# A mixture of experts whose hidden rows are turned by a transposing transfer, two tiles ahead of layer 2

## The chip, the cores and the metric

The kernel runs on one core of a Trainium2 chip. The metric is the device time of one execution in microseconds (us); the median of three runs of the kernel before is 546.21 us (545.89 to 548.42).

## What is computed

A block of cross attention (16 heads, 64 context tokens) on x of shape 4 x 512 x 256, followed by a mixture of 8 experts of which each token takes two. The part that matters here is the mixture:

```python
flat = x.reshape(-1, d)                                   # 2048 tokens x 256
probs = softmax(flat @ gate_W)                            # 8 experts
topk_w, topk_idx = top_k(probs, 2);  topk_w /= topk_w.sum()
out = 0.5 * gelu(flat @ shared_W + shared_b)
for e in range(8):
    h = gelu(flat @ W1[e] + b1[e])                        # 256 -> 1024
    out = out + combine[:, e:e + 1] * (h @ W2[e] + b2[e]) # 1024 -> 256
out = layernorm(out) * gamma + beta
```

## The kernel before, in words

Stages: preparation of the attention's products; attention over 16 tiles of 128 tokens, while the experts' weights are loaded and split into a high and a low fp16 part that stay in SBUF; routing, which sorts the 4096 choices by expert into at most MTILES = 39 tiles of 128 rows of one expert each (unused rows point to padding); the mixture over these 39 tiles; a last stage that normalises and writes.

The mixture runs `mix(g, u)` on every engine with i = 2g + u, and each engine works through its own list in that order. Steps 0 to 3 and those from 36 on are written out, the others run in a loop of four steps a turn. The semaphores do the rest. In step i:

- TensorE turns the hidden rows of tile i-1 (L1326: 8 blocks of 128x128 fp32, from `h32` in SBUF to PSUM banks 2 and 3), multiplies layer 1 of tile i (L1336: 12 matmuls of 512 columns into banks 0 and 1), turns the input rows of tile i+1 (L1305), and multiplies layer 2 of tile i-1 (L1348 and L1352: 8 + 8 matmuls into bank 4, with `g16` as the stationary operand).
- VectorE writes the row numbers of tile i+2 for the gather (L989), copies layer 1's result from PSUM to `h32` (L1026, two halves), takes the low part of the input rows of tile i+1 (L994), adds b2 to layer 2's result of tile i-1 and weighs it (L1036, L1038, L1040, L1043), and then takes the low part of the hidden values of tile i (L1015, two halves).
- ScalarE takes the high part of the input rows (L715), applies gelu with b1 as a bias per partition to the turned values (L741, 8 calls of 128x128) and writes their high fp16 part (L746, two halves).
- GpSimd gathers the rows of tile i+2 from DRAM (L537) and adds the rows of tile i-1 onto the accumulator in DRAM (L562, an indirect DMA with an add). An add waits for the landing of the one before it. In the steps 0 to 3 it also adds beta to a quarter of X (L566).
- SyncE issues nothing in the mixture; it waits for the last adds and then loads the accumulator for the last stage.

b1 reaches SBUF with the unturned rows early, is turned once by TensorE (L1284) and copied to `b1T` (L729). The first gathers come after VectorE has written the table of rows; the expert of each tile (`etile`, L1001 to L1004) follows them.

## Time and profile before

| What | Value |
|---|---|
| median of 3 runs | 546.21 us |
| the profiled execution's own span | 547.5 us |
| TensorE busy | 473.6 us, 86% |
| VectorE busy | 344.3 us, 63% |
| ScalarE busy | 303.9 us, 56% |
| GpSimd busy | 273.2 us, 50% |
| mixture, about | 230 us to 511 us of the span |

The page gives the busy time of each engine, the span in 40 equal slices with busy tenths, the granted clock of TensorE and the share of the DMA engines, the chain of work that ended last, and the costliest groups of instructions. PE is TensorE, PEld its weight loads, DVE VectorE, ACT ScalarE, POOL GpSimd, SP SyncE; L1326 is line 1326 of the kernel before. All numbers below come from one profiled execution.

### The profile page before, as it was taken

How to read it: one execution, taken by the hardware profiler on the slowest of the kernel's cores; microseconds unless marked ns; L12 is line 12 of the kernel's file. 1: busy time of each engine (PE TensorE's matmuls, PEld its weight loads, DVE VectorE, ACT ScalarE, POOL GpSimd, SP SyncE). 2: the span in 40 equal slices, each digit the busy share in tenths (PEclk: the TensorE clock that was granted, in tenths of full speed). 3: DMA queues.
4: the chain of work that ended last, by engine and by line, in shares of the span. 5: the costliest groups of instructions: out<-in, count | busy, mean ns of one | idle time of the engine just before them, and what ended most of it. 6: DMA issues, size and time to landing. Idle time of an engine off the chain costs nothing.

```text
span 547.5 us, 10374 instructions
## 1 busy us (share of the span) xinstructions
PE 473.6 (86%) x2544; PEld 305.0 (56%) x2545; DVE 344.3 (63%) x768; ACT 303.9 (56%) x689; POOL 273.2 (50%) x250
## 2 busy tenths in 40 slices
PE   5898889999999989888699999999999999998200
PEld 4686557767777755444355555555556555555000
DVE  0785747767777359546766666666666666666284
ACT  1797776766767645134445656555555565555040
POOL 4557776776778638234533343333344333342163
PEclk9999989999999975788889999999999999999655
DMA  7943323223323433141212222222222222222432
GB/s 252 363 151 122 115 96 116 94 87 109 103 86 102 132 119 115 57 136 19 31 31 38 38 38 38 40 40 44 38 38 38 40 47 38 38 40 25 116 114 92
DMA packets 35259, 46.23 MB, mean 84 GB/s; under 512 B 3297, under 2 KB 30754, under 8 KB 35106
## 3 DMA queue, kind: packets, MB, share of 16 engines
q1 hardware_dynamic: 26064, 33.82, 18.6%
q0 software_dynamic: 7536, 10.36, 11.8%
q10 hardware_dynamic: 1634, 1.75, 1.1%
q8 instruction: 12, 0.20, 0.1%
q14 instruction: 13, 0.11, 0.1%
HBM read 32.29 MB, written 11.53 MB: 80 GB/s over the span
## 4 chain that ended last, share of the span: by engine, by line
PE 66%; DVE 12%; DMA 6%; issue 5%; ACT 5%; POOL 4%; POOLq 0%; ACTq 0%; SPq 0%; DVEq 0%
PE PS L1336 16%; PE PS L1348 13%; PE PS L1251 9%; PE PS L1352 7%; PE PS L1326 7%; PE PS L1207 4%; DVE AT L1015 2%; DMA stage<-L_ffn_W 2%; PE PS L1211 2%; PE PS L1227 2%; PE PS L1125 2%; DVE AT L972 2%; PE PS L1305 1%; POOL WE L294 1%; DMA AT<-xn_rows,gslot 1%
## 5 line engine op out<-in xcount | busy, mean ns | idle before, releaser
L741 ACT ACTIVATE AT<-PS,b1T 128x128 f32<-128x128 f32 x312 | 88.6, 366 | 105.8 <-PE PS L1326 105.7
L1015 DVE SCALAR_TENSOR_TENSOR AT<-AT 128x512 f16<-128x512 f32 x78 | 64.9, 836 | 79.8 <-ACT AT L746 79.8
L1348 PE MATMUL PS<-WE,AT 128*128 x312 | 109.7, 395 | 3.2 <-ACT AT L746 2.3
L562 POOL DMA_INDIRECT acc_rows<-AT,sslot x39 | 62.7, 1607 | 94.7 <-DVE AT L1043 94.7
L1336 PE MATMUL PS<-WE,R 128*128 x468 | 108.7, 382 | 0.0
L1352 PE MATMUL PS<-WE,AT 128*128 x312 | 88.0, 282 | 7.4 <-DVE AT L1015 7.3
L537 POOL DMA_INDIRECT AT<-xn_rows,gslot x39 | 38.7, 993 | 86.1 <-DVE gslot L989 76.2
L294 POOL TENSOR_TENSOR WE<-stage,WE 128x1024 f16<-128x1024 f32 (+1 forms) x32 | 69.7, 2182 | 23.2 <-ACT stage L287 22.6
L1336 PEld LDWEIGHTS PS<-WE,R 128*128 128x128 f16 x468 | 46.1, 99 | 47.9 <-issue 1.9
L1251 PE MATMUL PS<-WE,AT 128*128 128x256 f32 (+1 forms) x256 | 60.1, 389 | 0.0
L1026 DVE COPY AT<-PS 128x512 f32<-128x512 f32 x78 | 50.0, 681 | 5.4 <-PE PS L1336 5.4
L1251 PEld LDWEIGHTS PS<-WE,AT 128*128 128x128 f32 x256 | 48.5, 195 | 6.8 <-ACT AT L670 0.2
L1348 PEld LDWEIGHTS PS<-WE,AT 128*128 128x128 f16 x312 | 31.4, 101 | 36.4 <-issue 9.9
L746 ACT ACTIVATE AT<-AT 128x512 f16<-128x512 f32 x78 | 49.1, 629 | 2.5
L1326 PE MATMUL PS<-ident,AT 128*128 128x128 f32 x312 | 42.1, 277 | 2.9 <-issue 2.7
L1326 PEld LDWEIGHTS PS<-ident,AT 128*128 128x128 f32 x312 | 34.0, 141 | 14.2 <-issue 12.7
L1352 PEld LDWEIGHTS PS<-WE,AT 128*128 128x128 f16 x312 | 31.4, 101 | 16.9 <-DVE AT L1015 9.7
L486 POOL TENSOR_TENSOR AT<-AT,rinv 128x512 f32<-128x512 f32 x32 | 32.7, 1045 | 14.0 <-DVE rinv L883 14.0
L286 ACT ACTIVATE WE<-stage 128x1024 f16<-128x1024 f32 (+1 forms) x32 | 33.7, 1053 | 6.9 <-DMA stage<-L_ffn_W 6.8
L1207 PE MATMUL PS<-WE,BUF 128*128 128x512 f16 (+1 forms) x128 | 32.8, 378 | 1.7 <-ACT BUF L607 0.9
L287 ACT ACTIVATE stage<-stage 128x1024 f32<-128x1024 f32 x32 | 33.5, 1048 | 0.0
L862 DVE TENSOR_REDUCE mx<-PS 128x8 f32<-128x512 f32 x32 | 22.1, 689 | 16.2 <-PE PS L1211 15.6
(166 smaller groups left out, 695.7 us busy)
## 6 DMA issues: line engine op xcount, KB each, us to landing
stage<-L_ffn_W SPq DMA_DIRECT2D x30, 512.0 KB, 3.5
X<-x SPq DMA_DIRECT2D x4, 512.0 KB, 12.7
xn_rows<-BUF SPq DMA_DIRECT2D x16, 128.0 KB, 1.7
XR<-BUF SPq DMA_DIRECT2D x16, 128.0 KB, 2.0
acc_rows<-XR SPq DMA_DIRECT2D x4, 512.0 KB, 3.3
AT<-acc_rows SPq DMA_DIRECT2D x4, 512.0 KB, 5.7
out<-X SPq DMA_DIRECT2D x4, 512.0 KB, 2.9
WE<-L_xattn_Wk SPq DMA_DIRECT2D x2, 512.0 KB, 7.0
```

The costliest lines, as they stand in the source:

```text
L294: pool.tensor_tensor(at(W16[:, :, 1, :], k), stage[:, s, :], at(W16[:, :, 0, :], k), ALU.subtract).then_inc(pool_lo, 1)
L562: pool.indirect_dma_start(acc_dram, bass.IndirectOffsetOnAxis(ap=scol[s], axis=0), ys[:, s, :], None, compute_op=ALU.add).then_inc(sc[s], 16)
L741: m = act.activation(g32[:, j, :], PS[:, 2 + h, P * (j % 4):P * (j % 4 + 1)], ACT.Gelu, bias=b1T[:, bass.ds(e * HC + j, 1)], scale=1 / W_S ...
L746: act.activation(g16[:, 0, 4 * h:4 * h + 4, :].rearrange("p j n -> p (j n)"), g32[:, 4 * h:4 * h + 4, :].rearrange("p j n -> p (j n)"), AC ...
L1015: dve.scalar_tensor_tensor(g16[:, 1, part, :].rearrange("p j n -> p (j n)"), g32[:, part, :].rearrange("p j n -> p (j n)"), H_SCALE, g16[: ...
L1026: dve.tensor_copy(h32[:, BANK * h:BANK * (h + 1)], PS[:, h, :]).then_inc(h_ready, 1)
L1207: pe.matmul(S_ps[h], xnT16[u][:, HIGH, c, :], a, start=(c == 0 and w == HIGH), stop=False)
L1251: m = pe.matmul(O_ps, PT[:, v, j, :], at(VO[:, :, j, :], b), start=(j == 0), stop=(j == JC - 1))
L1326: m = pe.transpose(PS[:, 2 + h, P * j:P * (j + 1)], h32[:, c0:c0 + P], ident[:, :])
L1336: m = pe.matmul(PS[:, h, :], xsT16[:, a, c, :], wp, start=(n == 0 and a == HIGH), stop=(n == 3))
L1348: pe.matmul(PS[:, 4, :].rearrange("p (a n) -> p a n", a=2), g16[:, HIGH, j, :], w, start=(j == 0), stop=False, skip_group_check=True)
L1352: m = pe.matmul(PS[:, 4, 0:D], g16[:, LOW, j, :], w[:, 0, :], start=False, stop=(j == HC - 1), skip_group_check=True)
```

## The change

The hidden rows are no longer turned by TensorE. VectorE adds b1 and the scale while it takes layer 1's result from PSUM, so the bias now lies along the free dimension and each of the 128 partitions needs its expert's whole row of b1: GpSimd gathers it for every tile from DRAM (`gather_bias`, 128 rows of 4 KB into `b1r[u]`) by row numbers that VectorE writes beside the token numbers. ScalarE applies gelu to `h32` in two calls of 512 columns and writes the high part; VectorE writes the low part; both go as rows to `g_rows[u]`, which lies in the weights' staging buffer. SyncE then issues one transposing transfer per tile (`turn`), which turns both parts, 128 rows of 2048 fp16 values, into `gT[u]`. Layer 2 reads `gT[u]` and runs in the step of the tile after next (MIX_LAG = 2), as do the adding of b2, the weighing and the accumulation; the loop over the steps becomes one step longer. Layer 1 alternates between PSUM banks 0, 1 and 2, 3. The table of experts is made for 128 partitions and ahead of the first gathers. The one-time turning of b1 goes. Semaphores, and declarations that only follow from this, are left out below.

```diff
@@ -97,9 +97,9 @@
-        g16 = AT[:, 0:1024].bitcast(f16).rearrange("p (a j n) -> p a j n", a=2, j=HC)
+        b1r = [AT[:, 0:1024], AT[:, 2048:3072]]
         h32 = AT[:, 1024:2048]
-        g32 = AT[:, 2048:3072].rearrange("p (j n) -> p j n", j=HC)
+        g_rows = [stage[:, s, :].bitcast(f16).rearrange("p (a n) -> p a n", a=2) for s in range(2)]
@@ -114,7 +114,9 @@
...
-        cmp = BUF[0:1, 640:640 + MTILES * EXPERTS].rearrange("p (m e) -> p m e", e=EXPERTS)
+        cmp = BUF[:, 640:640 + MTILES * EXPERTS].rearrange("p (m e) -> p m e", e=EXPERTS)
+        gT = [BUF[:, 1024 * s:1024 * (s + 1)].bitcast(f16).rearrange("p (a j n) -> p a j n", a=2, j=HC)
+              for s in range(2)]
@@ -353,6 +355,7 @@
         M_PEEL_END = 36
+        MIX_LAG = 2
@@ -361,7 +364,7 @@
                     step(2 * pair + n, 1)
-            for i in range(M_PEEL_END, MTILES + 1):
+            for i in range(M_PEEL_END, MTILES + MIX_LAG):
@@ -412,6 +415,20 @@
                          .rearrange("p (e n) -> p e n", e=EXPERTS)).then_inc(ld_b2, 16)
...
+            def turn(g, u):
+                i = 2 * g + u
+                if not isinstance(i, int) or i < MTILES:
+                    wait(sp, gl_ready, 2 * i + 2)
+                    alone(sp, g, sp_waits)
+                    wait(sp, y_mm, i - 1)
+                    alone(sp, g, sp_waits)
+                    sp.dma_start_transpose(out=gT[u][:, :, :, :].rearrange("p a j n -> p (a j) n"),
+                                           in_=g_rows[u][:, :, :].rearrange("p a n -> p (a n)")
+                                           ).then_inc(turned[u], 16)
...
+            mixture_steps(sp, turn)
@@ -537,8 +554,17 @@
+            def gather_bias(g, u):
+                i = 2 * g + u
+                wait(pool, h_ready, 2 * i - 2)
+                alone(pool, g, pool_waits)
+                pool.indirect_dma_start(b1r[u], None, b1, bass.IndirectOffsetOnAxis(ap=ecol[u], axis=0)
+                                        ).then_inc(ld_b1r[u], 16)
...
             gather(0, 1)
+            gather_bias(0, 0)
+            gather_bias(0, 1)
@@ -553,14 +579,15 @@
                     gather(g + 1, u)
-                if not static or i >= 1:
-                    s = 1 - u
-                    wait(pool, y_ready, i)
...
-                    wait(pool, sc[u], 16 * g)
+                if not static or i >= MIX_LAG:
+                    wait(pool, y_ready, i - MIX_LAG + 1)
...
+                    wait(pool, sc[1 - u], 16 * (g - 1 + u))
                     alone(pool, g, pool_waits)
-                    pool.indirect_dma_start(acc_dram, bass.IndirectOffsetOnAxis(ap=scol[s], axis=0), ys[:, s, :],
-                                            None, compute_op=ALU.add).then_inc(sc[s], 16)
+                    pool.indirect_dma_start(acc_dram, bass.IndirectOffsetOnAxis(ap=scol[u], axis=0), ys[:, u, :],
+                                            None, compute_op=ALU.add).then_inc(sc[u], 16)
+                if not static or i + 2 < MTILES:
+                    gather_bias(g + 1, u)
@@ -724,31 +750,20 @@
                     last_high(1 + t // 4)
-                if t == 11:
-                    act.wait_ge(b1_mm, 1)
-                    act.activation(b1T[:, :], PS[:, 5, 0:EXPERTS * HC], ACT.Copy).then_inc(b1_ready, 1)
-            act.wait_ge(b1_ready, 1)
-            act.wait_ge(etile_ready, 1)
...
                 def hidden(h):
-                    wait(act, hT_mm, 2 * i + h + 1)
-                    wait(act, gl_ready, 2 * i - 2 + h + 1)
-                    for j in range(4 * h, 4 * h + 4):
-                        m = act.activation(g32[:, j, :], PS[:, 2 + h, P * (j % 4):P * (j % 4 + 1)], ACT.Gelu,
-                                           bias=b1T[:, bass.ds(e * HC + j, 1)], scale=1 / W_SCALE)
-                    m.then_inc(gelu_done, 1)
+                    part = slice(BANK * h, BANK * (h + 1))
+                    wait(act, h_ready, 2 * i + h + 1)
+                    act.activation(h32[:, part], h32[:, part], ACT.Gelu).then_inc(gelu_done, 1)
                     wait(act, gelu_done, 2 * i + h + 1)
-                    wait(act, y_mm, i)
-                    act.activation(g16[:, 0, 4 * h:4 * h + 4, :].rearrange("p j n -> p (j n)"),
-                                   g32[:, 4 * h:4 * h + 4, :].rearrange("p j n -> p (j n)"), ACT.Copy,
-                                   scale=H_SCALE).then_inc(gh_ready, 1)
...
-                if not static or i < MTILES:
-                    e = act.value_load(col(etile, i), min_val=0, max_val=EXPERTS - 1)
+                    wait(act, turned[u], 16 * g)
+                    act.activation(g_rows[u][:, 0, part], h32[:, part], ACT.Copy, scale=H_SCALE
+                                   ).then_inc(gh_ready, 1)
@@ -986,7 +1001,8 @@
                 wait(dve, ga[s], 16 * r)
-                dve.tensor_copy(gcol[s], col(gidx, i)).then_inc(gi_ready, 1)
+                wait(dve, ld_b1r[s], 16 * r)
+                dve.tensor_copy(gslot[:, s, :], at(src_rows, i)).then_inc(gi_ready, 1)
@@ -994,15 +1010,16 @@
+            ME = [P, MTILES, EXPERTS]
+            link(dve.tensor_tensor(cmp[:, :, :], iota_m[:, :].unsqueeze(2).to_broadcast(ME),
+                                   first.unsqueeze(1).to_broadcast(ME), ALU.is_ge))
+            link(dve.tensor_reduce(etf[:, :], cmp[:, :, :], AX, ALU.add))
+            link(dve.tensor_scalar(src_rows[:, :, 1], etf[:, :], -1.0, None, ALU.add))
+            dve.tensor_scalar(etile[:, :], etf[0:1, :], -1.0, None, ALU.add).then_inc(etile_ready, 1)
+            dve.wait_ge(etile_ready, 1)
...
-            ME = [1, MTILES, EXPERTS]
-            link(dve.tensor_tensor(cmp[:, :, :], iota_m[0:1, :].unsqueeze(2).to_broadcast(ME),
-                                   first[0:1, :].unsqueeze(1).to_broadcast(ME), ALU.is_ge))
-            link(dve.tensor_reduce(etf[:, :], cmp[:, :, :], AX, ALU.add))
-            dve.tensor_scalar(etile[:, :], etf[:, :], -1.0, None, ALU.add).then_inc(etile_ready, 1)
-            dve.wait_ge(etile_ready, 1)
@@ -1011,36 +1028,37 @@
                     wait(dve, gh_ready, 2 * i + h + 1)
-                    part = slice(4 * h, 4 * h + 4)
-                    dve.scalar_tensor_tensor(g16[:, 1, part, :].rearrange("p j n -> p (j n)"),
-                                             g32[:, part, :].rearrange("p j n -> p (j n)"), H_SCALE,
-                                             g16[:, 0, part, :].rearrange("p j n -> p (j n)"), ALU.mult,
-                                             ALU.subtract).then_inc(gl_ready, 1)
+                    part = slice(BANK * h, BANK * (h + 1))
+                    dve.scalar_tensor_tensor(g_rows[u][:, 1, part], h32[:, part], H_SCALE, g_rows[u][:, 0, part],
+                                             ALU.mult, ALU.subtract).then_inc(gl_ready, 1)
...
                 if not static or i < MTILES:
+                    wait(dve, ld_b1r[u], 16 * (g + 1))
                     for h in range(2):
+                        part = slice(BANK * h, BANK * (h + 1))
                         wait(dve, h_mm, 2 * i + h + 1)
-                        wait(dve, hT_mm, 2 * i - 2 + h + 1)
-                        dve.tensor_copy(h32[:, BANK * h:BANK * (h + 1)], PS[:, h, :]).then_inc(h_ready, 1)
+                        wait(dve, gl_ready, 2 * i - 2 + h + 1)
+                        dve.scalar_tensor_tensor(h32[:, part], PS[:, 2 * u + h, :], 1 / W_SCALE, b1r[u][:, part],
+                                                 ALU.mult, ALU.add).then_inc(h_ready, 1)
...
                     rows_low(i + 1)
-                if not static or i >= 1:
-                    s = 1 - u
-                    e = dve.value_load(col(etile, i - 1), min_val=0, max_val=EXPERTS - 1)
-                    if static and i == 1:
+                if not static or i >= MIX_LAG:
+                    s, k = u, i - MIX_LAG
+                    e = dve.value_load(col(etile, k), min_val=0, max_val=EXPERTS - 1)
+                    if static and k == 0:
                         dve.wait_ge(ld_b2, 16)
-                    wait(dve, y_mm, i)
-                    wait(dve, sc[s], 16 * (g - s))
+                    wait(dve, y_mm, k + 1)
+                    wait(dve, sc[s], 16 * (g - 1))
...
                                              ALU.mult, ALU.add).then_inc(y1_ready, 1)
-                    dve.tensor_copy(scol[s], col(sidx, i - 1))
-                    wait(dve, y1_ready, i)
+                    dve.tensor_copy(scol[s], col(sidx, k))
+                    wait(dve, y1_ready, k + 1)
...
                                              ALU.mult, ALU.add).then_inc(yb_ready, 1)
-                    wait(dve, yb_ready, i)
-                    dve.tensor_scalar(ys[:, s, :], ys[:, s, :], col(tab[:, 1, :], i - 1), None, ALU.mult
+                    wait(dve, yb_ready, k + 1)
+                    dve.tensor_scalar(ys[:, s, :], ys[:, s, :], col(tab[:, 1, :], k), None, ALU.mult
@@ -1317,39 +1331,29 @@
                     pe.wait_ge(z_gelu, TILES)
-                if not static or i >= 1:
-                    for h in range(2):
-                        wait(pe, h_ready, 2 * i - 2 + h + 1)
-                        wait(pe, gelu_done, 2 * i - 4 + h + 1)
-                        for j in range(4):
-                            c0 = BANK * h + P * j
-                            m = pe.transpose(PS[:, 2 + h, P * j:P * (j + 1)], h32[:, c0:c0 + P], ident[:, :])
-                        m.then_inc(hT_mm, 1)
...
                     for h in range(2):
-                        wait(pe, h_ready, 2 * i - 2 + h + 1)
+                        wait(pe, h_ready, 2 * i - 4 + h + 1)
...
                             for a in ((HIGH, LOW) if w == HIGH else (HIGH,)):
-                                m = pe.matmul(PS[:, h, :], xsT16[:, a, c, :], wp, start=(n == 0 and a == HIGH),
+                                m = pe.matmul(PS[:, 2 * u + h, :], xsT16[:, a, c, :], wp, start=(n == 0 and a == HIGH),
...
                     transpose_rows(g + (u + 1) // 2, 1 - u)
-                if not static or i >= 1:
-                    e = pe.value_load(col(etile, i - 1), min_val=0, max_val=EXPERTS - 1)
-                    wait(pe, yb_ready, i - 1)
+                if not static or i >= MIX_LAG:
+                    k = i - MIX_LAG
+                    e = pe.value_load(col(etile, k), min_val=0, max_val=EXPERTS - 1)
+                    wait(pe, yb_ready, k)
+                    wait(pe, turned[u], 16 * g)
                     for j in range(HC):
-                        if j % 4 == 0:
-                            wait(pe, gh_ready, 2 * i - 2 + j // 4 + 1)
                         w = at4(W16e[:, :, DC + j // 4, :, D * (j % 4):D * (j % 4 + 1)], e)
-                        pe.matmul(PS[:, 4, :].rearrange("p (a n) -> p a n", a=2), g16[:, HIGH, j, :], w,
+                        pe.matmul(PS[:, 4, :].rearrange("p (a n) -> p a n", a=2), gT[u][:, HIGH, j, :], w,
                                   start=(j == 0), stop=False, skip_group_check=True)
-                        if j % 4 == 0:
-                            wait(pe, gl_ready, 2 * i - 2 + j // 4 + 1)
-                        m = pe.matmul(PS[:, 4, 0:D], g16[:, LOW, j, :], w[:, 0, :], start=False,
+                        m = pe.matmul(PS[:, 4, 0:D], gT[u][:, LOW, j, :], w[:, 0, :], start=False,
```

## Rows read from the trace of the kernel before

**Rows 1.** The page: busy tenths of TensorE in 40 slices, and its granted clock.
```profile
PE   5898889999999989888699999999999999998200
...
PEclk9999989999999975788889999999999999999655
```

**Rows 2.** Windows: stretch, then PE, PEld, DVE, ACT, POOL busy, clock, DMA share, GB/s.
```profile
247.00:278.00 31.00, 23.71 (x113) 12.72 (x111) 21.85 (x30) 11.43 (x33) 14.97 (x9) 0.83 0.15 25
292.00:496.00 204.00, 200.69 (x1183) 118.37 (x1181) 130.40 (x309) 118.40 (x341) 79.16 (x61) 1.00 0.25 40
```

**Rows 3.** Chain that ended last, whole span: start us, us, what.
```profile
292.18 0.87 PE PS L1326 x8
293.06 2.59 PE PS L1336 x12
...
495.94 0.87 PE PS L1326 x8
```

**Rows 4.** The same chain from 285 to 312 us: the rest of one step.
```profile
295.64 0.22 PE PS L1305 x2
...
298.46 0.42 issue
```

**Rows 5.** Groups by form, 292 to 496: busy us, mean ns | idle before, releaser.
```profile
L562 POOL DMA_INDIRECT acc_rows<-AT,sslot x31 | 49.4, 1594 | 62.0 <-DVE AT L1043 62.0
L1015 DVE SCALAR_TENSOR_TENSOR AT<-AT 128x512 f16<-128x512 f32 x62 | 42.9, 692 | 67.3 <-ACT AT L746 67.3
L1026 DVE COPY AT<-PS 128x512 f32<-128x512 f32 x62 | 39.7, 682 | 0.0
L746 ACT ACTIVATE AT<-AT 128x512 f16<-128x512 f32 x62 | 39.0, 629 | 2.0
...
L1326 PE MATMUL PS<-ident,AT 128*128 128x128 f32 x251 | 34.0, 278 | 2.7 <-issue 2.7
L537 POOL DMA_INDIRECT AT<-xn_rows,gslot x30 | 29.7, 991 | 59.9 <-DVE gslot L989 59.9
```

**Rows 6.** Timeline from 404 us: VectorE's block on layer 2's result, GpSimd after it.
```profile
403.77 0.42 DVE L1036 SCALAR_TENSOR_TENSOR AT<-PS,XR 128x256 f32<-128x256 f32 x1
...
404.80 0.35 DVE L1043 TENSOR_SCALAR AT<-AT,R 128x256 f32<-128x256 f32 x1
...
406.00 1.59 POOL L562 DMA_INDIRECT acc_rows<-AT,sslot  x1 [1.89 <-DVE AT L1043]
```

**Rows 7.** DMA issues of the whole span: KB each, median us to landing.
```profile
stage<-L_ffn_W SPq DMA_DIRECT2D x30, 512.0 KB, 3.5
xn_rows<-BUF SPq DMA_DIRECT2D x16, 128.0 KB, 1.7
...
AT<-xn_rows,gslot POOLq DMA_INDIRECT x39, 2.8
acc_rows<-AT,sslot POOLq DMA_INDIRECT x39, 3.8
```

**Rows 8.** The page, DMA queues: packets, MB, share of 16 engines' span.
```profile
q1 hardware_dynamic: 26064, 33.82, 18.6%
```

**Rows 9.** Timeline from 245 us: one of the four steps with L566.
```profile
249.42 4.54 DVE L1015 SCALAR_TENSOR_TENSOR AT<-AT 128x512 f16<-128x512 f32 x2 [0.93 <-ACT AT L746]
249.87 2.92 POOL L566 TENSOR_TENSOR X<-X,tbet 128x1024 f32<-128x1024 f32 x1
```

**Rows 10.** Timeline from 212 us: the table of experts before the mixture.
```profile
226.38 0.46 DVE L1001 TENSOR_TENSOR BUF<-iota_m,BUF 1x312 f32<-1x312 f32 x1
```

**Rows 11.** Timeline from 500 us: the last tile.
```profile
501.89 1.04 PE L1326 MATMUL PS<-ident,AT 128*128 128x128 f32 x8
...
504.69 0.39 PE L1348 MATMUL PS<-WE,AT 128*128 x1 [1.76 <-ACT AT L746]
...
507.10 0.63 PE L1348 MATMUL PS<-WE,AT 128*128 x1
...
510.29 0.35 DVE L1043 TENSOR_SCALAR AT<-AT,R 128x256 f32<-128x256 f32 x1
```

29 lines of the change are left out of this document (12 added, 17 removed).

## Prediction, written before the changed kernel was run

> **What bounds the kernel now.** I read the page first. TensorE's busy tenths stand at 8 or 9 nearly everywhere and its granted clock is low only around the routing and at the end [rows 1]. Then the windows: from 292 to 496 us TensorE is busy 200.7 of 204 us at full clock (2.4 GHz), VectorE 130, ScalarE 118, GpSimd 79 [rows 2]. There only what TensorE does itself counts. The chain agrees: it steps from the turning of the hidden rows (L1326) to layer 1 (L1336), to the turning of the input rows and to layer 2, and again to L1326, 31 steps from 292.18 to 495.94 us, 6.57 us each [rows 3]. One step is layer 1 2.59, the input rows 0.22, layer 2 from 295.86 to 298.46 = 2.60 [rows 4], and L1326 about 1.08 (34.0 us over 31 steps, less a little for the gaps between its rows [rows 5]): 6.5, and about 0.1 of issue on average. In the six steps ahead of 292 us another thing binds: the window from 247 to 278 us holds 113 matmuls, three steps of 38, so 10.4 us each [rows 2], since VectorE's L1015 takes 4.54 us for its two halves beside GpSimd's L566 instead of 2 x 0.69 [rows 5, 9].
>
> **What the change takes from TensorE.** L1326 goes. The same step without it is 2.59 + 0.22 + 2.60 + 0.1 = 5.5 us. If nothing took its place, 31 steps x 1.07 = 33 us would go, and that is the whole prize in the steady stretch.
>
> **VectorE and ScalarE stay covered.** L1026 becomes an operation with two sources on the same 128x512; L1015, which has two sources, takes 0.69 us against 0.68 [rows 5], so nothing is added. ScalarE's eight calls of L741 become two of 128x512, like L746 at 0.63 [rows 5]. To follow the cycle let E be the end of layer 2 in a step. VectorE then works 405.15 - 403.77 = 1.4 us on its result [rows 6], 1.4 on the two low halves, 1.3 to 1.4 on the two halves of the next tile (L1026) [rows 5], 0.4 on input rows, which have the 256 columns of L1036 [rows 6], and a small copy of row numbers: E + 4.7, less than the 5.5 after which the next layer 1 wants it. The low parts, and so the rows to be turned, are ready at E + 2.8 to 2.9. The one-time turning of b1 by TensorE was outside the chain; I give it nothing.
>
> **The transposing transfer: the term that decides.** Its data are ready at E + 2.9 and layer 2 of that tile would start at E + 5.5 + 2.8 = E + 8.3, so a latency L (SyncE's waits and issue, up to the landing) of 5.4 us is covered. Beyond that a cycle over two steps binds: 2.9 for VectorE, L, 2.6 for layer 2 gives two periods, T = (5.5 + L)/2. The same landing frees `g_rows` for ScalarE's copy of the tile after next, behind which its gelu of the other half is queued and VectorE's low part waits; that copy comes about E + 9.9, later than layer 2's need, so it isn't the first to feel a late transfer. SyncE has nothing behind its waits until the last stage. A late transfer gives back all of L1326 at T = 6.57, L = 7.6 us. The trace shows no such transfer, so I bound it. Below: a plain load of the same 512 KB lands 3.5 us after its issue [rows 7]. Above: if each of its 2048 pieces of 128 values (16 blocks x 128 rows) cost what a packet of queue 1 costs on average, 547.5 x 18.6% x 16 / 26064 = 62 ns [rows 8], the 16 engines would need 2048 x 62 / 16 = 7.9 us for a tile, and with the 1.7 us of a small store [rows 7] L would be 9.6. I take it nearer to the plain load, as the bytes are the same and the pieces are large parts of a packet, and add what it meets: the gathers and adds of a step hold the engines for 25% of 6.57 = 1.65 us [rows 2], and the new gather of b1, 512 KB at queue 1's 3.0 us per MB (101.8 us for 33.82 MB [rows 8]), for 1.6 us. 3.5 + 1.6 + 1.65 = 6.75 if it meets both whole, 5.1 to 5.4 if it meets neither or one; I take 6.4 to 6.5, T = 6.0. The DMA engines would then be held 1.65 + 1.6 + 1.6 = 4.9 of 6.0 us.
>
> The Trainium skill, "Advanced Engine Details and Errata", section X-Bar Transpose (TRN2), says that such transfers are as fast as regular ones, 350 to 400 GB/s; "DMA: Bandwidth & Descriptors" (Latency and other measured facts) has 261 GB/s for one kernel. An estimate from the latter is 2.0 us of data for a tile, which speaks for the low side. Nothing in the trace shows either.
>
> **The gather of b1 on GpSimd's queue.** It stands behind the add of tile i-2, and behind it stands the gather of rows i+3. Each of them takes 1.0 us of GpSimd (L537), the add 1.6 [rows 5], so 3.6 us and some gaps of 5.5: not full. But it lengthens a chain: E + 1.4, the add starts 0.85 later (405.15 to 406.00 [rows 6]), 1.6 for it, 1.0 for the gather of b1, two gaps of about 0.3, then the gather of rows, 2.8 to its landing [rows 7], 0.2 to turn them and 2.6 of layer 2 to the next E but one: 11.0, T = 5.5. If the rows also wait behind 1.6 us of b1's data, and the issue takes as long as an add's, 13.2, T = 6.6. I take 5.9, below the other chain. If the cover goes, this costs up to 0.6 us a step over mine. Beside it, gi_ready now also waits for b1's landing; the landing, some 4 us after issue, lies ahead of that wait.
>
> **Start, early steps, end.** The table of experts moves ahead of the first gathers. L1001 and its like, 0.46 [rows 10] for each of two and a small one more, delay the first gather and all behind it by about 1.3 us (128x312 instead of 1x312; L1026 with 128x512 takes 0.68 [rows 5], so the width costs little); bounds 0 and 2. In the four steps with L566 the slow L1015 no longer stands ahead of the next layer 2: VectorE's own cycle there is 4.5 + 1.4 + 1.3 + 0.4 + 0.5 of waits = 8.1 us against 10.4. I count -5 for the six early steps in all (-9 if all of it comes, +2 if the two gathers of 512 KB and the first turning are late). At the end the lag shows: now the last tile takes 510.6 - 501.9 = 8.7 us from its L1326 to its last result [rows 11]. Afterwards the last tile's rows must be turned with no other work beside it, and part of layer 2 runs at the 1.2 GHz that already shows there (0.63 us a matmul at 507.10, against the 0.39 at 504.69). From the last layer 1 on I count 16.5 to 19 instead of 12.4: +5 (+3 to +8).
>
> **The sum.** 31 x (6.0 - 6.57) = -17.7; +1.3; -5; +5: -16.4. From the profiled execution's 547.5 that is 531.1, and as the median of the runs lies 1.3 us under it, 530.
>
> **Rivals.**
> - Full gain: everything hides, T = 5.5: -33 + 1.3 - 5 + 5 gives 514; 509 with the best of the early steps. Against it: 1 us less time per step and twice the bytes on the DMA engines.
> - The transposing transfer is dear (the slower side). It decides from L = 7.6 us on. By the bound above, the latency alone gives T = 7.6, 578 us; but the engines' own 7.9 + 1.65 + 1.6 = 11.2 us a tile is the harder bound, 31 x 4.6 + 1 = +144, 690 us. TensorE would idle for part of each step, and the early steps, 76% busy, already show a mean clock of 0.83 [rows 2], so layer 2 in the cycle could run at 1.2 GHz too. For it: the transfer moves the same bytes in 2048 small pieces, and no row shows its kind. The Trainium skill, "VectorE: DVE Perf Modes" (The three transpose paths), puts a DMA transpose of one 128x128 block at 1309 ns; sixteen one after another would be 21 us a tile, an estimate far beyond this rival. No row here shows it. Were it so, the time would near 1000 us.
> - GpSimd's chain, or a crowd on the DMA engines, takes the place of L1326: T = 6.6 to 6.9, 547 to 558 us.
> - It lands within 0.5%: T = 6.43 to 6.6.
>
> **Chances and range.** Forecast, T = 5.6 to 6.4 (517 to 543): 0.42. Full gain (509 to 517): 0.10. Within 0.5%: 0.09. GpSimd's chain or the crowd: 0.10. Dear transfer: 0.29, half of it above 640. 0.5%, 2.7 us, is about what a measurement of this kernel can tell from no change. Faster 0.52, same 0.09, slower 0.39. The range must reach into the dear case until no more than 0.2 is left out: 511 to 650. The likeliest case's own is 517 to 541.
>
> **What would show it.** Right: no L1326; steps of 6.0 us in the mixture; a transposing transfer of 5 to 7 us to landing, with layer 2 waiting for it for half a microsecond or less per step; VectorE and ScalarE not the releasers; the DMA share near 0.8. Wrong: layer 2 waiting for the transfer for microseconds and a DMA share near 1 (dear transfer); TensorE's L1305 waiting for the gather of rows (GpSimd's chain); TensorE busy throughout (full gain). If SyncE itself is busy for most of a step issuing, that is a bound I haven't in the sum.

## The result and the profile after

The changed kernel takes 606.62 us (median of 4 runs, 604.61 to 609.08), the kernel before 547.32 beside it: ratio 1.107 (1.102 to 1.112). It is slower, where 530 us had been forecast. The profiled execution spans 607.3 us at a mean granted clock of 0.889; that of before 547.5. In ratios, executions over 1.5% longer than their kernel's shortest are left out: of the kernels below one of four of a3_bias_first, four of six of a4_act_bias with its profiled one, and one of ten of b4_pe_bias, of 1611 us.

The steps say where the 60 us are. A step runs from one tile's first matmul of layer 1 to the next tile's, read from the timeline of TensorE. The first six are the early steps, then come 32 steady ones, then the end, from the last layer 1 to the end of the span. The steady step is the mean of the first 30 of the 32, here and in the runs below.

| | first layer 1 at | six early steps | steady step | end |
|---|---|---|---|---|
| before | 233.9 | 51.8 | 6.60 | 50.8 |
| after | 235.2 | 44.3 | 8.58 | 53.5 |
| difference | +1.3 | -7.5 | 32 x 1.98 = +63 | +2.7 |

So the whole loss, and more, lies in the steady steps. The page of the kernel after: PE, granted clock and DMA share in 40 slices, the DMA queues, the chain of work by engine and line, and three of its groups.

```profile
PE   5897899999999896677788777777788777778400
...
PEclk9999999999999667888888888899988888899855
DMA  7933323333333416887667668877666678877443
...
q1 hardware_dynamic: 107184, 54.27, 37.1%
...
PE 35%; DMA 24%; issue 15%; DVE 12%; POOL 8%; ACT 4%; POOLq 1%; DVEq 1%; SPq 0%
DMA AT<-xn_rows,gslot 16%; PE PS L1354 9%; PE PS L1269 8%; PE PS L1356 4%; PE PS L1225 4%; DMA acc_rows<-AT,sslot 4%; POOL AT L561 3%; PE PS L1229 2%; PE PS L1245 2%; DMA stage<-L_ffn_W 2%; PE PS L1143 1%; DVE AT L987 1%; PE PS L1319 1%; DVE AT L1058 1%; POOL acc_rows L587 1%
...
L1354 PE MATMUL PS<-WE,BUF 128*128 x312 | 133.9, 460 | 17.7 <-issue 12.2
...
L1319 PE MATMUL PS<-ident,AT 128*128 128x128 f32 x78 | 16.5, 294 | 66.7 <-DMA AT<-xn_rows,gslot 66.7
...
L1043 DVE SCALAR_TENSOR_TENSOR AT<-PS,AT 128x512 f32<-128x512 f32 x78 | 50.2, 685 | 6.2 <-DMA AT<-L_ffn_b,gslot 3.0
```

Where TensorE stood at 9 [rows 1] it stands at 7 or 8, its clock has fallen to 0.8 or 0.9, and queue 1 holds 37.1% of the engines' span instead of 18.6% [rows 8]. The largest single line of the chain is the gather of input rows. The windows (busy time and count of PE, PEld, DVE, ACT, POOL, then clock, DMA share, GB/s) of an early stretch and a steady one:

```profile
247.00:278.00 31.00, 25.19 (x111) 11.95 (x109) 18.17 (x36) 9.93 (x19) 18.54 (x12) 0.83 0.68 153
310.00:500.00 190.00, 143.07 (x669) 71.19 (x668) 92.96 (x224) 60.20 (x110) 80.42 (x67) 0.90 0.71 152
```

A step now has 12 + 2 + 16 = 30 matmuls: 669 are 22.3 steps, 8.5 us each, of which TensorE works 6.4 at a clock of 0.90 [rows 2 for before]. Who waits for whom from 310 to 540 us (engine and line, releaser: us in total, times, longest), the two rows that matter for the path:

```profile
PE PS L1319 <- DMA AT<-xn_rows,gslot: 46.3, 13, 3.8
...
POOL acc_rows L587 <- DMA acc_rows<-AT,sslot: 31.5, 13, 2.5
```

The turning of the input rows (L1319) waits 13 times in 27 steps, every second step, up to 3.8 us. The rows of the transposing transfer (issue min/median/max in ns, its waiters, its time to landing):

```profile
L426 SPq DMA_TRANSPOSE BUF<-stage x39: 1761/2628/3299, 242.6 to 563.5; - x39
...
  PE PS L1354: 5.5, 3
...
DMA to landing us min/median/max: 5.2/5.5/9.2
```

The landing is counted from the start of SyncE's issue, which takes 2.6 of the 5.5 us. Layer 2 waited for it three times in the whole execution, 5.5 us in all. It is not what is late. The chain of the stretch from 378 to 402 us shows what is (start us, us, what):

```profile
379.81 0.45 POOL acc_rows L587
...
381.90 0.97 POOL AT L561
382.88 0.30 issue
383.18 5.84 DMA AT<-xn_rows,gslot
...
389.07 0.44 PE PS L1319 x2
389.51 0.54 issue
390.05 0.39 PE PS L1354
...
394.73 0.08 DVE AT L1054
...
396.96 0.45 POOL acc_rows L587
```

This is a closed cycle of 396.96 - 379.81 = 17.15 us, and it covers two steps, 8.6 each: an add on GpSimd's queue (2.1 until the next on the queue), the gather of b1 (1.3), the gather of rows for a tile (5.8 to its landing), its turning, up to the start of layer 2 (1.0), layer 2 of an earlier tile, which stands behind that turning on TensorE (4.7), VectorE's work on the result and the start of the next add (2.2). TensorE in the same stretch:

```profile
382.51 2.75 PE L1342 MATMUL PS<-WE,R 128*128 x12
389.07 0.44 PE L1319 MATMUL PS<-ident,AT 128*128 128x128 f32 x2 [3.81 <-DMA AT<-xn_rows,gslot]
...
390.83 0.63 PE L1354 MATMUL PS<-WE,BUF 128*128 x1
...
394.33 2.75 PE L1342 MATMUL PS<-WE,R 128*128 x12
```

From the third on, the rows of layer 2 behind the idle time of 3.81 us take 0.63 us where others take 0.38. The window from 390.6 to 394 us has a granted clock of 0.50, 1.2 GHz instead of 2.4:

```profile
390.60:394.00 3.40, 3.40 (x12) 1.66 (x11) 0.17 (x1) 1.78 (x3) 0.34 (x1) 0.50 0.73 208
```

The clock thus lengthens the path that made the idle time. The step from 382.5 to 394.3 takes 11.8 us, the next 5.4.

Why the gather lands so late can be read from the queues. Queue 0 is GpSimd's, queue 1 SyncE's. From 381.6 to 384 us (first line) and from 384 to 388.7 us:

```profile
q1 hardware_dynamic: 1808, 0.46, 107.0%
...
q0 software_dynamic: 336, 0.79, 60.5%
```

The add was issued at 379.81, the gather of b1 at 381.90 and the gather of rows at 383.18 us, yet up to 384 us the only packets are those of the transposing transfer; no packet of queue 0 runs. Then come the packets of all three, add, b1 and rows, and the rows land at 389.02 us.

### The profile page after: what moved, and what is told of

Its sections match the earlier page's. It is cut to its first block, busy times and chain, and to the rows that moved or that the text cites. A ratio compares the mean times of both kernels' runs of the same rounds, so it can differ in the third digit from the quotient of the medians.

```text
span 607.3 us, 9239 instructions
## 1 busy us (share of the span) xinstructions
PE 465.5 (77%) x2231; PEld 278.8 (46%) x2232; DVE 335.0 (55%) x769; ACT 261.2 (43%) x453; POOL 314.5 (52%) x289
## 3 DMA queue, kind: packets, MB, share of 16 engines
q1 hardware_dynamic: 107184, 54.27, 37.1%
## 4 chain that ended last, share of the span: by engine, by line
PE 35%; DMA 24%; issue 15%; DVE 12%; POOL 8%; ACT 4%; POOLq 1%; DVEq 1%; SPq 0%
DMA AT<-xn_rows,gslot 16%; PE PS L1354 9%; PE PS L1269 8%; PE PS L1356 4%; PE PS L1225 4%; DMA acc_rows<-AT,sslot 4%; POOL AT L561 3%; PE PS L1229 2%; PE PS L1245 2%; DMA stage<-L_ffn_W 2%; PE PS L1143 1%; DVE AT L987 1%; PE PS L1319 1%; DVE AT L1058 1%; POOL acc_rows L587 1%
## 5 line engine op out<-in xcount | busy, mean ns | idle before, releaser
L1354 PE MATMUL PS<-WE,BUF 128*128 x312 | 133.9, 460 | 17.7 <-issue 12.2
L1356 PE MATMUL PS<-WE,BUF 128*128 x312 | 99.5, 319 | 0.0
L1054 DVE SCALAR_TENSOR_TENSOR AT<-PS,XR 128x256 f32<-128x256 f32 x39 | 16.6, 425 | 103.3 <-PE PS L1356 103.2
L1354 PEld LDWEIGHTS PS<-WE,BUF 128*128 128x128 f16 x312 | 35.5, 114 | 70.8 <-issue 50.0
L1319 PE MATMUL PS<-ident,AT 128*128 128x128 f32 x78 | 16.5, 294 | 66.7 <-DMA AT<-xn_rows,gslot 66.7
L1032 DVE SCALAR_TENSOR_TENSOR stage<-AT,stage 128x512 f16<-128x512 f32 x78 | 52.8, 714 | 2.5 <-ACT stage L764 2.5
L1043 DVE SCALAR_TENSOR_TENSOR AT<-PS,AT 128x512 f32<-128x512 f32 x78 | 50.2, 685 | 6.2 <-DMA AT<-L_ffn_b,gslot 3.0
L761 ACT ACTIVATE AT<-AT 128x512 f32<-128x512 f32 x78 | 48.3, 619 | 9.6 <-DVE AT L1043 9.6
L764 ACT ACTIVATE stage<-AT 128x512 f16<-128x512 f32 x78 | 49.1, 630 | 3.8
L1319 PEld LDWEIGHTS PS<-ident,AT 128*128 128x128 f32 x78 | 9.5, 144 | 80.1 <-DMA AT<-xn_rows,gslot 72.4
L561 POOL DMA_INDIRECT AT<-L_ffn_b,gslot x39 | 38.2, 979 | 11.9 <-issue 11.0
L1356 PEld LDWEIGHTS PS<-WE,BUF 128*128 128x128 f16 x312 | 35.8, 115 | 8.2
```

Source lines behind the costliest of these rows:

```text
L561: pool.indirect_dma_start(b1r[u], None, b1, bass.IndirectOffsetOnAxis(ap=ecol[u], axis=0)).then_inc(ld_b1r[u], 16)
L761: act.activation(h32[:, part], h32[:, part], ACT.Gelu).then_inc(gelu_done, 1)
L764: act.activation(g_rows[u][:, 0, part], h32[:, part], ACT.Copy, scale=H_SCALE).then_inc(gh_ready, 1)
L1032: dve.scalar_tensor_tensor(g_rows[u][:, 1, part], h32[:, part], H_SCALE, g_rows[u][:, 0, part], ALU.mult, ALU.subtract).then_inc(gl_ready, 1)
L1043: dve.scalar_tensor_tensor(h32[:, part], PS[:, 2 * u + h, :], 1 / W_SCALE, b1r[u][:, part], ALU.mult, ALU.add).then_inc(h_ready, 1)
L1354: pe.matmul(PS[:, 4, :].rearrange("p (a n) -> p a n", a=2), gT[u][:, HIGH, j, :], w, start=(j == 0), stop=False, skip_group_check=True)
```

## The experiments

The explanations to be told apart: (A) the adds wait for the landing of the add ahead of them; (B) the DMA engines' load or the landing of the transposing transfer is the limit; (C) the closed cycle above, through the gather of rows and the order of TensorE's work. "Steady step" and the other stretches are as in the table above. Medians of landings are over the whole kernel, from the DMA issues.

**a1_no_bias: the changed kernel without its gathers of b1 from tile 2 on.** The b1 of the first two tiles is used for all. VectorE's waits for the later landings of b1 go with the gathers.

```diff
                                             None, compute_op=ALU.add).then_inc(sc[u], 16)
-                if not static or i + 2 < MTILES:
-                    gather_bias(g + 1, u)
```

> Leaves out the gathers of b1 for all tiles but the first two (later tiles use stale rows of b1); the transposing transfer, the lag and everything else stay. Theory G (GpSimd's chain: add, then gather of b1, then gather of rows behind b1's 512 KB, then TensorE's turning of those rows, then layer 2): the gather of rows lands some 3 to 4 us after its issue instead of 4.9, the two-step cycle of 17 us loses the 1.3 us of b1's issue and some 2 us of landing, the clock comes back, a step takes 6.0 to 6.8 us, the whole 525 to 560 us. Theory D (the transposing transfer crowds the DMA engines and makes every landing late): the gather of rows still lands after some 4.5 us or more, a step takes 7.5 us or more, the whole 580 us or more.

535.18 us (before: 546.22); steady step 6.41. The gather of rows lands after 4.0 us instead of 4.9, the transfer still after 5.4. The gathers of b1, with the waits for them, thus carry 2.2 of the 8.58 us. The transfer alone isn't enough to make the kernel slower than before.

**a2_one_block: the transfer turns one 128x128 block instead of sixteen.** Layer 2 uses that block for all of its sums.

```diff
-                    sp.dma_start_transpose(out=gT[u][:, :, :, :].rearrange("p a j n -> p (a j) n"),
-                                           in_=g_rows[u][:, :, :].rearrange("p a n -> p (a n)")
+                    sp.dma_start_transpose(out=gT[u][:, 0, 0:1, :], in_=g_rows[u][:, 0, 0:P]
```

> Leaves out 15 of the 16 blocks of the transposing transfer (one block of 128x128 per tile is turned, and layer 2 reads that block in place of all sixteen, with as many matmuls as before); the gathers of b1 stay. Theory G: the gather of rows still stands behind b1's gather, its landing falls by at most 1 us, a step takes 7.3 to 8 us, the whole 575 to 600 us. Theory D: the gather of rows lands after 3 us or so, a step takes 6.0 to 6.5 us, the whole 525 to 550 us. The transfer's own landing should fall from 5.5 us to about 2 us if its cost goes with its blocks.

548.03 us; steady step 6.92. The DMA issues of this kernel:

```profile
AT<-xn_rows,gslot POOLq DMA_INDIRECT x39, 3.7
AT<-L_ffn_b,gslot POOLq DMA_INDIRECT x39, 4.7
BUF<-stage SPq DMA_TRANSPOSE x39, 2.2
acc_rows<-AT,sslot POOLq DMA_INDIRECT x39, 4.0
```

With the transfer cut, the gather of rows lands after 3.7 instead of 4.9 us, b1's after 4.7 instead of 6.0 and the add after 4.0 instead of 5.7. The step, 6.92 us, lies between what the two expectations had, and the time is that of the other, D. So each addition is dearer beside the other: one alone leaves a step of 6.4 or 6.9 us, both make it 8.58.

**c1_neither: both cuts at once.** What is left is the change's order of work and its lag of two tiles. The edit is that of the two above.

> Leaves out both transfers of the changed kernel: b1 is gathered for the first two tiles only, and of the transposing transfer one block of sixteen is left, which layer 2 reads in place of all. The order of work, the lag and all of TensorE's matmuls stay. If the order of work is sound and only the transfers' landings are dear, TensorE is the bound and a step takes the 5.5 us of the sum in the prediction: 31 x 0.9 less than the kernel without b1's gathers (535 us), so 500 to 512 us. If the order itself costs (the lag, the waits of GpSimd), a step stays at 6.0 us or more: 520 us or more.

513.51 us (before: 548.26), just over the 500 to 512 expected for a sound order; steady step 5.66. The rows land after 2.8 us again, as before [rows 7]. Its chain in the same stretch is TensorE alone:

```profile
381.88 0.22 PE PS L1351
382.10 0.11 PE PS L1353
382.20 2.59 PE PS L1339 x12
384.80 0.22 PE PS L1316 x2
```

The prize of the prediction is real, and the order by hand is sound. From 5.66 us the gathers of b1 add 1.26 (a2) and the transfer 0.75 (a1), both together 2.92. The 0.9 beyond their sum is about what the low clock costs in layer 2: 4.7 instead of 2.6 us once in two steps.

**a3_bias_first: b1's gather ahead of the add on GpSimd's queue.**

```diff
                     gather(g + 1, u)
+                    gather_bias(g + 1, u)
...
-                if not static or i + 2 < MTILES:
-                    gather_bias(g + 1, u)
```

> Only the order on GpSimd's queue changes: in each step the gather of b1 is issued ahead of the add onto the accumulator instead of behind it, so it no longer stands between the add and the next gather of rows. Same work, same bytes. Theory G: the chain from layer 2's result to the next gather of rows loses 1.3 us, and the gather of rows no longer stands directly behind 512 KB; a step takes 6.5 to 7.2 us, the whole 545 to 575 us. Theory D: the same transfers crowd the same engines, a step stays at 8 us or more, the whole 595 us or more.

569.26 us, ratio 1.036 (1.026 to 1.046); steady step 7.53, longer than the 6.5 to 7.2 expected. The same transfers, but now an add stands between the 512 KB of b1 and the gather of rows: the rows land after 3.9 us instead of 4.9. This one exchange takes 37 us off the changed kernel.

**a4_act_bias: b1 loaded as one plain transfer of 512 KB on ScalarE's queue.**

```diff
+                e = act.value_load(col(etile, i), min_val=0, max_val=EXPERTS - 1)
+                act.dma_start(b1r[u], b1[bass.ds(e, 1)].rearrange("o n -> (o n)").partition_broadcast(P)
+                              ).then_inc(ld_b1r[u], 16)
```

> b1 is no longer gathered by GpSimd: ScalarE issues, after its work of a step, one plain transfer of the expert's row to 128 partitions for the tile after next (the same 512 KB, on its own hardware queue). Theory G: GpSimd's chain is as in the kernel before, rows land after 3.5 us or so, a step takes 5.8 to 6.6 us, the whole 520 to 555 us, and what is late next is the transposing transfer. Theory D: the bytes are the same, landings stay at 4.5 us or more, a step takes 7.5 us or more, the whole 580 us or more.

Ratio 1.028 (1.021 to 1.035), which rests on 560.87 and 560.89 us alone. The profiled execution took 569.38 us and is read for its landings: b1 lands after 4.8 us, the rows after 4.3, with a DMA share of 0.88 from 310 to 500 us. GpSimd is freed of the gather and its slot, but the bytes stay. It helps about as much as the order does. Neither expectation came: one had the rows after 3.5 us and at most 555 us, the other 580 us or more.

**b3_two_acc: the adds of odd tiles go to a second tensor, so no add waits for the one just ahead of it.** The second tensor isn't added to the result.

```diff
-                    wait(pool, sc[1 - u], 16 * (g - 1 + u))
+                    wait(pool, sc[u], 16 * (g - 1))
...
-                    pool.indirect_dma_start(acc_dram, bass.IndirectOffsetOnAxis(ap=scol[u], axis=0), ys[:, u, :],
+                    pool.indirect_dma_start(acc_odd if u else acc_dram, bass.IndirectOffsetOnAxis(ap=scol[u], axis=0), ys[:, u, :],
```

> The changed kernel, but the adds of odd tiles go to a second DRAM tensor that is never read (so half of the experts' sum is left out), and an add waits only for the add two tiles before it. All transfers and bytes stay. Theory A (an add may only start when the one before has landed, 5.7 us now, which with 0.85 us to start is a floor of 6.5 us a step and holds back every second step): the releaser of the adds is VectorE alone, a step takes 7.5 us or less, the whole 580 us or less. If the chain through the gathers of b1 and of rows is the whole story, nothing changes by more than 10 us: 597 to 610 us.

618.78 us; steady step 8.74. The wait is gone and nothing is won: explanation A falls. The 31.5 us of waits in the profile after were slack. The time is 12 us over the changed kernel's, in a single run, where at most 10 up or down had been expected. With the adds no longer spaced, b1's gather lands after 6.5 us and the transfer after 7.8, and from 310 to 500 us TensorE's turning still waits for the gather of rows 11 times, 38.7 us in all.

**c2_rows_last: TensorE turns the next tile's rows behind layer 2, not ahead of it.** The whole work is done, and no transfer is touched.

```diff
-                if not static or i + 1 < MTILES:
-                    transpose_rows(g + (u + 1) // 2, 1 - u)
                 if not static or i >= MIX_LAG:
...
                     m.then_inc(y_mm, 1)
+                if not static or i + 1 < MTILES:
+                    transpose_rows(g + (u + 1) // 2, 1 - u)
```

> The changed kernel with one change in TensorE's order: the turning of the next tile's input rows stands behind layer 2 of the step instead of ahead of it. All transfers stay. Theory C (the two-step cycle layer 2, VectorE, add, gather of b1, gather of rows, turning of the rows, layer 2 is the bound): a late gather of rows no longer holds layer 2 and its result back, the cycle opens, at the price of about 1.2 us a step in which TensorE waits for the high and low parts of the rows: a step of 6.9 to 7.5 us, the whole 550 to 575 us. If the DMA engines' load itself is the bound (6 us of 16 engines a step and what crowding adds), a step stays at 8.3 us or more: 598 us or more.

561.63 us, ratio 1.026 (1.019 to 1.032); steady step 7.20. Its DMA issues, and its waits from 310 to 500 us:

```profile
AT<-xn_rows,gslot POOLq DMA_INDIRECT x39, 5.2
AT<-L_ffn_b,gslot POOLq DMA_INDIRECT x39, 6.2
BUF<-stage SPq DMA_TRANSPOSE x39, 5.5
acc_rows<-AT,sslot POOLq DMA_INDIRECT x39, 6.0
```

```profile
PE PS L1342 <- DVE R L1010: 35.9, 27, 1.7
DVE gslot L1005 <- DMA AT<-L_ffn_b,gslot: 30.8, 25, 1.9
...
PE PS L1352 <- DMA BUF<-stage: 4.8, 4, 1.9
```

The landings are as late as in the changed kernel, or later, and yet 1.4 us a step are gone, 45 of the 59 us. Layer 2 no longer stands behind the gather of rows, so the cycle is open: explanation C is shown. Explanation B falls as what sets 8.58 us, since the whole load is still there, in shorter steps: the DMA share rises from 0.71 to 0.83 from 310 to 500 us. TensorE's waits are at most 1.9 us each, and the granted clock stays at 1.00 from 310 to 440 us though TensorE is busy 102.7 of 130 us there, hardly more than in the changed kernel (97.2, at 0.91 of full clock). Up to 1.0 of the 1.4 us, layer 2's 2.1 in two steps, may thus be the clock's, which the cycle's own waits had brought about; no run separates it.

What is left above c1's 5.66 us is 1.5, and 1.33 of it is the price of this order, not of late rows: in every step layer 1 waits for VectorE's low part of the rows that TensorE has only just turned (L1010, 35.9 us in 27 waits), while the turning itself hardly waits for its gather. The step that occurs most often is 6.89 us. Ahead of a longer one the chain, from 378 to 396 us, runs through the landing of b1, for which VectorE's row numbers wait (L1005), and then through the transposing transfer.

**b1_turn_alone: the kernel before, with the transposing transfer added and its result unused.** SyncE issues it once a tile, from 512 KB of weights in SBUF into a buffer that nothing reads.

```diff
+                    wait(sp, turned[u], 16 * g)
+                    alone(sp, g, sp_waits)
+                    sp.dma_start_transpose(out=t_out[u], in_=t_in[u]).then_inc(turned[u], 16)
```

> The kernel before, whose work is whole, with one more thing: SyncE issues for every tile a transposing transfer of 128 x 2048 fp16 (from the weights in SBUF into a buffer that nobody reads), when the tile's low hidden parts are ready. Nothing waits for it. Theory S (the transfers slow each other on the DMA engines): the adds land after about 5.5 us instead of 3.8, the gathers after 3.5 to 4 instead of 2.8, and as the add of a tile waits for the landing of the one before it and starts 0.85 us after its data, a step of 6.57 us still holds them; 547 to 553 us. Against it (landings in the changed kernel are late only because GpSimd's queue is full): landings stay at 3.8 and 2.8 and the time is 546 us. Its own landing is 5.0 to 5.5 us and it holds the 16 engines for some 3 us a tile.

568.13 us, ratio 1.037 (1.031 to 1.043); steady step 7.27. The rows of its DMA issues, and of its queues from 310 to 500 us:

```profile
AT<-xn_rows,gslot POOLq DMA_INDIRECT x39, 4.7
...
acc_rows<-AT,sslot POOLq DMA_INDIRECT x39, 3.9
```

```profile
q1 hardware_dynamic: 55148, 13.90, 40.0%
```

No engine's work waits for this transfer, and it costs 0.67 us a step: the small gather lands after 4.7 us instead of 2.8. I had expected the adds to be late (5.5) and the time within 547 to 553; the adds land as before and the gather doesn't. The trace says why. A gather of rows is issued at 386.99 us, and the queues from 387.6 to 389.9 us (first line) and from 390.1 to 391.2 us read:

```profile
q1 hardware_dynamic: 1931, 0.49, 113.3%
...
q0 software_dynamic: 48, 0.13, 43.9%
```

No packet of queue 0 runs beside those of the transposing transfer, and the 48 of the gather come when they are done. The add issued at 383.65 us ran its 144 packets from 385.8 to 387.2 us, between two transfers. So in these stretches it is the moment of its issue that makes a transfer of queue 0 late, not its kind. The changed kernel's add of 379.81 us met the transposing transfer, as shown; in a1, without b1's gathers, adds meet it too (the one issued at 384.37 us has no packet from 385.6 to 387.8, while queue 1 has 1803), and the median is 5.6 us. In b4_pe_bias queue 0 has none from 382.6 to 384.8 us either, with an add issued at 381.48.

How the late gather costs 0.67 us is only in part seen. From 310 to 500 us TensorE waits 2.3 us for it, and 10.9 us in 24 waits of at most 0.6 stand ahead of layer 2, against 2.8 us of waits in all before. In every second step or so the chain goes through ScalarE's gelu (L758, L763). ScalarE's copy of the input rows does not hold the gelu back: in the step shown by the timeline it ends 2.8 us before the gelu starts, which waits for TensorE.

**b2_bias_alone: the kernel before, with the gather of b1 added and unused.**

```diff
+                if not static or i + 2 < MTILES:
+                    gather_bias(g + 1, u)
```

> The kernel before with the gather of b1 (128 rows of 4 KB per tile, into a buffer that nobody reads) at the same place in GpSimd's queue, behind the add, and with the same wait for its landing ahead of the next row numbers; the table of experts is made ahead of the first gathers. Theory G in its first form (the place in GpSimd's queue alone makes the chain): add, gather of b1, gather of rows give landings of 4 to 5 us for the rows and a step over 6.57 us, 555 to 575 us. The two-causes theory: without the transposing transfer the rows land after some 3.7 us, which a step of 6.57 us holds; 547 to 553 us.

550.67 us, ratio 1.008 (1.005 to 1.011); steady step 6.76; rows land after 3.1, b1 after 4.7, adds after 3.9. Alone beside TensorE's 6.6 us a step, 1 us of GpSimd and 512 KB are nearly hidden; on the changed order of work the same gather had added 1.26 us (a2 against c1).

**b4_pe_bias: the changed kernel, whole, with b1 added by TensorE.** b1 as two 16-bit parts stays in 16 partitions, one more matmul per half picks the expert's row, and ScalarE takes its gelu from PSUM.

```diff
+                        m = pe.matmul(PS[:, 2 * u + h, :], at(sel16, e), b1_16[:, BANK * h:BANK * (h + 1)],
+                                      start=False, stop=True)
...
+                    act.activation(h32[:, part], PS[:, 2 * u + h, :], ACT.Gelu, scale=1 / W_SCALE
+                                   ).then_inc(gelu_done, 1)
```

> A whole kernel: the transposing transfer and the lag stay, but b1 comes in by one more matmul per half of a tile (a row selector of 16 partitions times the fp16 high and low rows of all eight experts), so nothing is gathered for it and ScalarE takes gelu straight from PSUM. TensorE gets 2 x 0.21 us more a step than the kernel without gathers (a1: 535 us), VectorE loses its 1.3 us. If the adds' landing of 5.6 us is the bound that is left, a step stays at 6.5 to 6.8 us: 530 to 545 us. If VectorE's share of the cycle counted, a step takes 6.0 to 6.3 us: 515 to 530 us.

543.14 us, ratio 0.994 (0.991 to 0.996); steady step 6.52. TensorE is the bound again, busy 128.4 of 130 us from 310 to 440 us; the time was expected for another reason, the landing of the adds. Its timeline:

```profile
378.24 1.46 PE L1348 MATMUL PS<-WE,R 128*128 x6
379.63 0.38 PE L1350 MATMUL PS<-AT 16*128 16x512 f16 x1
379.95 1.47 PE L1348 MATMUL PS<-WE,R 128*128 x6
```

Each extra matmul takes 379.95 - 379.63 = 0.32 us, not the 0.21 expected, two of them 0.64 of the 1.07 that the change saves. The rows land after 4.0 us and layer 2 isn't held up.

**c3_beta_late: the kernel before, whole, with GpSimd's L566 moved behind the last add.**

```diff
-                if static and i < B:
-                    part = X[:, TPB * i:TPB * (i + 1), :]
-                    pool.tensor_tensor(part, part, tbet[:, :].unsqueeze(1).to_broadcast([P, TPB, D]), ALU.add
-                                       ).then_inc(x_beta, 1)
...
             mixture_steps(pool, mix)
+            for i in range(B):
+                part = X[:, TPB * i:TPB * (i + 1), :]
+                pool.tensor_tensor(part, part, tbet[:, :].unsqueeze(1).to_broadcast([P, TPB, D]), ALU.add
+                                   ).then_inc(x_beta, 1)
```

> The kernel before, whole, with one change: GpSimd adds beta to the four quarters of X (L566) after its last add of the mixture, while the last stage waits for the accumulator, instead of in the steps 0 to 3. The runs with the lag show that the first six steps need not take 52 us: 39 to 41 there. Theory: L566 beside L1015 costs the kernel before its 10.4 us steps; without it the six steps take 39.5 to 42 us, and the four operations of 2.4 us fit into the 9.7 us in which GpSimd is idle at the end: 532 to 538 us. If they come late there, or slow VectorE's first statistics, up to 5 us come back: 543 us.

537.98 us, ratio 0.982 (0.978 to 0.986): it beats both kernels. An early window and GpSimd at the end:

```profile
247.00:278.00 31.00, 29.85 (x175) 17.28 (x174) 19.95 (x49) 19.06 (x55) 11.98 (x9) 1.00 0.26 40
```

```profile
500.10 9.79 POOL L568 TENSOR_TENSOR X<-X,tbet 128x1024 f32<-128x1024 f32 x4
```

175 matmuls instead of 113 [rows 2] in that window: the six early steps take 39.4 us instead of 51.8, and the end only 1.4 us more. So these steps hold 12.4 us that can be had without the change, which itself won 7.5 in them.

## Why the prediction was wrong

**What it had right.** What bounds the kernel before, and TensorE's floor of 5.5 us (c1: 5.66). The transposing transfer's latency: 6.4 to 6.5 was taken with SyncE's waits and issue, and it lands 5.5 us after the start of the issue; layer 2 waited for it 3 times, so the dear-transfer rival, with 0.29 the largest on the slow side, didn't come. That 606.62 us lies within the range of 511 to 650 is luck: the range reached so far for that rival alone. The start came at +1.3 as forecast. The early steps gave -7.5 (-5 forecast, inside its bounds of -9 and +2), though c3 shows that they alone hold 12.4; VectorE and ScalarE stayed covered. The end cost +2.7 instead of +5; layer 2 of the last tiles ran mostly at the higher clock level, 0.38 us a row, where the forecast had part of it at the lower.

**The step that failed** is the one headed "The gather of b1 on GpSimd's queue". Its chain is the very cycle that binds. Its terms, for two steps:

| term | forecast | measured, from 379.81 us |
|---|---|---|
| VectorE and start of the add | 1.4 + 0.85 | 2.2 |
| add, b1's gather, gaps | 1.6 + 1.0 + 0.6 | 2.1 + 1.3 = 3.4 |
| rows to landing | 2.8 | 5.84 |
| turning | 0.2 | 1.0 |
| layer 2 | 2.6 | 4.7 |
| sum | 11.0 (bound 13.2) | 17.15 |

Two terms carry five of the six missing us. The landing of the gather was taken from [rows 7], without the new load; the bound added b1's 1.6 us of data, but not the transposing transfer beside it, during which queue 0 stands still, nor the add that stands ahead of b1 in the queue when both have had to wait. b1_turn_alone shows what the transfer does alone (2.8 to 4.7), a1 too (4.0), and a3 what b1's place directly ahead does (4.9 to 3.9 when it goes). The second is the clock: for the steady steps the low level was considered only within the rival of the dear transfer. Here it came with waits of 3.8 us for the gather. The rival "GpSimd's chain" thus had the right mechanism, the wrong size (T = 6.6 to 6.9 for 8.58), and a chance of 0.10. 32 x (8.58 - 6.60) = 63 us, with +1.3, -7.5 and +2.7, makes the 60 us between the two profiled executions.

The same section says that b1's landing, "some 4 us after issue", lies ahead of VectorE's new wait for it. It doesn't: b1 lands after 6.0 us, and from 310 to 540 us VectorE's row numbers, and the taking of layer 1's result behind them, wait for it 13 times, 41.1 us in all. In the chain from 378 to 402 us this wait has no part; in c2, with the cycle open, it does.

**The engine time of the transfer was mis-sized too.** From 310 to 500 us queue 1 of the changed kernel reads:

```profile
q1 hardware_dynamic: 45760, 11.54, 36.8%
q0 software_dynamic: 7392, 17.31, 34.6%
```

That is 0.368 x 190 = 69.9 us in 22.3 steps, 3.1 us of all engines a tile, where 1.6 had been taken; the gathers and adds hold 2.9 more (3.25 forecast). Together 6.1 us a step of packet time, where 4.9 had been forecast; c2 agrees, 0.83 x 7.20 = 6.0. This sum is not a floor for the step, since packet times overlap: the short stretches above show shares of 107% and 113%. Where the transfer runs alone, in b1_turn_alone, 0.49 MB pass in 2.3 us, an estimate of 2.5 us for a whole transfer. But it says that T = 6.0 would have left the engines little slack, and no run here shows a step of 6.0 with the whole load. The bound of 7.9 us was too high in turn: there are 45760 / 22.3 = 2050 packets a tile, as the prediction counted, but 24 ns each, not 62. The forecast between the two had two slips of its own. It called the pieces large parts of a packet, but a packet of [rows 8] holds 33.82 MB / 26064 = 1298 bytes and a piece 256. And with 3.5 us and neither of the two that it may meet its sum is 3.5, with one 5.1, not "5.1 to 5.4".

The Trainium skill, "Advanced Engine Details and Errata", section X-Bar Transpose (TRN2), has such transfers as fast as regular ones, at 350 to 400 GB/s, and "DMA: Bandwidth & Descriptors" (Latency and other measured facts) 261 GB/s for one kernel, from which 2.0 us a tile had been estimated. Here 0.49 MB in 2.3 us are 213 GB/s where the transfer has the engines to itself (b1_turn_alone), and by its packet time in the changed kernel 0.524 MB in 3.1 us are 169: the measurement decides, and it is below both. The 1309 ns for one block in "VectorE: DVE Perf Modes" (The three transpose paths) don't add up to 21 us: one block lands after 2.2 us (a2), sixteen after 5.5.

**What stays open.** Why queue 0 stands still while a transposing transfer runs, and whether it does so in every case: one stretch was read in each of four kernels. By which waits the late gather in b1_turn_alone costs the whole 0.67 us a step. That the 0.9 us beyond the sum of the two parts is the clock's price fits in size, but no run holds the clock by itself.

## What to carry to other kernels

When work is taken off the bounding engine, follow each closed cycle through the queues again, with landing times as they will be under the new load and not as the old trace has them, and where a cycle makes TensorE idle for microseconds, work it out at the low clock too (here 2.1 us more for one layer 2). Where one engine's stream has an instruction that waits for a transfer, put the work that is ready ahead of it: that exchange alone was worth 45 us here. And look for an elementwise operation on GpSimd beside one with two sources on VectorE: moving it gave 1.8% here, with no other change.

## What the runs showed of the hardware that I had not expected

- A transposing transfer of 512 KB within the core's memory lands 5.5 us after the start of its issue, of which the issue takes SyncE 2.6 us. Alone on the 16 DMA engines its packets pass 0.49 MB in 2.3 us (b1_turn_alone).
- In four such stretches, of the changed kernel, a1, b1_turn_alone and b4, no packet of GpSimd's queue runs beside them, though a transfer stands issued there: its packets come when the transposing ones are done. A gather of 128 rows lands after 4.7 us instead of 2.8 so, even if nothing waits for the transfer itself.
- With the transfer cut to one block, the same gather lands after 3.7 us directly behind 512 KB of b1 on its queue (a2), and after 2.8 without them (c1). With both it is 4.9 in the median and 5.84 in the cycle shown.
- From 310 to 440 us TensorE was busy 102.7 us in c2, with waits of at most 1.9 us, and kept a granted clock of 1.00; in the changed kernel it was busy 97.2 us, with waits of 3.8, and had 0.91.
- A matmul with 16 contracted rows and 512 columns took 0.32 us of the stream, where one of layer 1 takes 2.59 / 12 = 0.22.
